# Second layer's gate computed with tokens on partitions, gated and chosen in an earlier order

**Trace summary.** The page is one execution under the profiler, slowest core; times in us unless marked ns, Lnnn a source line. Parts: engine busy times, 40 slices in busy tenths (PEclk is TensorE's granted clock), DMA queues, the critical chain, the costliest instruction groups (busy, mean ns, idle before and its releaser), DMA issues.

```text
span 1656.2 us, 25626 instructions
## 1 busy us (share of the span) xinstructions
PE 1493.5 (90%) x6346; PEld 775.3 (47%) x6347; DVE 922.1 (56%) x2800; ACT 341.3 (21%) x681; POOL 466.6 (28%) x328
## 2 busy tenths in 40 slices
PE   4888999999997895999999379999999999999993
PEld 1334445755454563545544145555555555555551
DVE  6564434233334564537956856666666666666662
ACT  4231211010011222202113122222222222222220
POOL 0000000000000450005221245555545555555553
PEclk9979999999997897999999589999999999999997
DMA  7000001110005355201061037888888999998776
GB/s 252 1 1 1 1 1 51 52 63 16 0 32 184 127 177 183 75 0 47 1 209 50 25 98 200 237 236 205 218 219 234 261 296 254 298 278 197 198 200 106
DMA packets 142161, 218.79 MB, mean 132 GB/s; under 512 B 12099, under 2 KB 82586, under 8 KB 141755
## 3 DMA queue, kind: packets, MB, share of 16 engines
q1 hardware_dynamic: 113676, 148.68, 27.8%
q0 software_dynamic: 28432, 69.42, 19.3%
HBM read 178.41 MB, written 45.83 MB: 135 GB/s over the span
## 4 chain that ended last, share of the span: by engine, by line
PE 86%; DVE 6%; issue 2%; ACT 1%; DMA 1%; DVEq 1%; SPq 1%; POOL 0%; POOLq 0%; ACTq 0%
PE ps L1927 25%; PE ps L1833 14%; PE ps L1943 13%; PE ps L1760 8%; PE ps L1911 3%; PE ps L2063 3%; PE ps L2015 2%; PE ps L2017 2%; PE ps L1935 2%; PE ps L2156 2%; PE ps L1902 2%; PE ps L1805 1%; PE ps L1791 1%; DVE H L1394 1%; PE ps L1994 1%
## 5 line engine op out<-in xcount | busy, mean ns | idle before, releaser
L1927 PE MATMUL ps<-AT,T 128*128 x872 | 395.1, 596 | 1.0 <-ACT T L832 0.9
L1927 PEld LDWEIGHTS ps<-AT,T 128*128 128x128 f32 x872 | 158.3, 192 | 159.5 <-issue 159.5
L1943 PE MATMUL ps<-AT,T 128*128 x432 | 203.3, 593 | 0.0
L1144 DVE TENSOR_TENSOR T<-W 125x1280 bf16<-125x1280 bf16 x113 | 168.6, 1492 | 0.0
L731 POOL DMA_INDIRECT out<-T,W x54 | 86.9, 1609 | 149.1 <-DVE T L1181 139.1
L731 POOL DMA_INDIRECT layer_norm_rows<-T,W x54 | 85.6, 1586 | 131.8 <-DVE T L1181 124.6
L1833 PE MATMUL ps<-W,T 128*125 128x512 f32 x240 | 109.4, 611 | 2.8 <-DVE T L1597 2.3
L1393 DVE TENSOR_SCALAR H<-H,X 125x125 f16<-125x125 f16 x207 | 52.5, 254 | 105.3 <-PE ps L2063 97.6
L838 ACT ACTIVATE T<-ps 128x256 f32<-128x256 f32 x109 | 41.7, 383 | 335.3 <-PE ps L1927 335.3
L743 POOL CAST H<-cols 125x80 bf16<-125x80 f32 x1 | 0.3, 318 | 390.8 <-PE ps L1760 390.8
L701 POOL DMA_INDIRECT T<-layer_norm_rows,W x56 | 93.5, 1669 | 41.2 <-DVE W L1164 25.0
(11 more groups left out here) (375 smaller groups left out, 2186.6 us busy)
## 6 DMA issues: line engine op xcount, KB each, us to landing
AT<-in_w SPq DMA_DIRECT2D x192, 512.0 KB, 6.3
layer_norm_rows<-XN SPq DMA_DIRECT2D x20, 224.0 KB
W<-in_w1e SPq DMA_DIRECT2D x8, 512.0 KB, 4.3
W<-in_w2e SPq DMA_DIRECT2D x8, 512.0 KB, 6.0
X<-in_x SPq DMA_DIRECT2D x10, 250.0 KB
layer_norm_rows<-in_zeros_d SPq DMA_DIRECT2D x9, 256.0 KB, 6.0
T<-in_x SPq DMA_DIRECT2D x10, 224.0 KB
XN<-expert_rows SPq DMA_DIRECT2D x10, 224.0 KB
```

The lines of the kernel that those rows point to most:

```text
L1144: V.tensor_tensor(m.hot[j], m.iota128.rearrange("p (a s) -> p a s", a=1).to_broadcast([NP, NT, SB]), m.shifted[j].rearrange("p (t a) -> p ...
L1927: last = mm(p, xt_[j][:, k * 128:(k + 1) * 128], weights(e, k * m.width, m.width), start=(m.gated and k == 0), stop=(k == KD - 1))
L1943: last = mm(psum[B_Y[j]][:, :], htb[j][:, c * 128:(c + 1) * 128], weights(e, KD * m.width + c * D, D), start=(c == 0), stop=(c == 1))
```

**Timings so far.**

| what | value |
|---|---|
| median of 3 executions | 1655.9 us (1652.23 to 1659.72) |
| profiled execution, its own time | 1658.05 us |
| its span | 1656.2 us |
| mean granted TensorE clock | 0.949 |
| busy: TensorE, VectorE, ScalarE, GpSimd | 90%, 56%, 21%, 28% |
| chain that ended last, TensorE's share | 86% |
| the products "out" and "gcn" (L1833), their share of that chain | 14% |
| the block loop's expert products (L1927, L1943), their share of it | 25%, 13% |

**Computes.**

```python
xn = _layernorm(x, axis=-1)
x = x + _L1_gnn_ref(xn, ...)[...] + _L1_mix_ref(xn[None], ...)[0]        # aggregate + attention, with its own norm
x = x + _L1_ffn_ref(_layernorm(x, axis=-1)[None], ...)[0]

def _gate(x2, gate_w, gate_b):            # 64 experts, 8 groups of 8, 4 groups kept, 8 experts kept
    scores = jax.nn.sigmoid(x2 @ gate_w.T)
    s = (scores + gate_b).reshape(T, G, E // G)
    group_scores = jax.lax.top_k(s, 2)[0].sum(-1)
    top_groups = jax.lax.top_k(group_scores, TOPK_G)[1]
    ...
    idx = jax.lax.top_k(s, K)[1]
    w = jnp.take_along_axis(scores, idx, axis=1)
    w = w / w.sum(-1, keepdims=True) * SCALE
    return (w, idx)
...
    pos = (jnp.cumsum(oh, axis=0) * oh).sum(-1) - 1      # rank of a token in its expert
    xb = jnp.zeros((E, CAP, DIM)).at[flat_e, pos].set(x_rep, mode='drop')
    h = silu(einsum(xb, w1)) * einsum(xb, w3)
    y = einsum(h, w2) ... weighted by w, summed over the 8 choices
```

**Modification.** The gate product swaps its operands: the turned rows (125 tokens) are loaded as weights and the 64 columns of the gate's matrix are streamed, four pairs for each tile, so that the scores come out with tokens on partitions. ScalarE takes the sigmoid straight from there into the scores; the turning of the scores and its copy are gone. The order is new on all engines: part 0 is turned and gated before the "gcn" products of part 1, the ranks of part 0 come before part 1's turning, and the ranks of part 1 before that of part 2. VectorE chooses part 0 ahead of finishing part 1, and part 1 ahead of finishing part 2. GpSimd splits part 0's weights between its multiplications by gamma.

```diff
             def gates(b):
+                t0, t1 = TB[b]
                 p = take(act, ("gate", b))
-                cn = (TB[b][1] - TB[b][0]) * NP
-                nc.scalar.activation(gate_cols[:, 0:cn], p[0:E1, 0:cn], ACT.Sigmoid).then_inc(act_used, 1)
-
-            def scores(b):
-                t0, t1 = TB[b]
-                p = take(act, ("score", b))
-                nc.scalar.activation(score[:, E1 * t0:E1 * t1], p[0:NP, 0:E1 * (t1 - t0)], ACT.Copy
+                nc.scalar.activation(score[:, E1 * t0:E1 * t1], p[0:NP, 0:E1 * (t1 - t0)], ACT.Sigmoid
                                      ).then_inc(act_used, 1)
 
             mean_free(XN, yr, 0, u_ready)
             mean_free(XN, X, 0, xn_ready)
+            turned_part(0)
             mean_free(XN, yr, 1, u_ready)
-            turned_part(0)
+            gates(0)
             mean_free(XN, X, 1, xn_ready)
-            gates(0)
-            scores(0)
             turned_part(1)
             gates(1)
             mean_free(XN, yr, 2, u_ready)
-            scores(1)
             mean_free(XN, X, 2, xn_ready)
             turned_part(2)
             gates(2)
-            scores(2)
             block_loop(m1)
...
             mixed(*TB[0])
             finished(*TB[0])
             mixed(*TB[1])
+            choose(0)
             finished(*TB[1])
-            choose(0)
+            weigh(0)
             mixed(*TB[2])
-            weigh(0)
             keep(0)
+            choose(1)
             finished(*TB[2])
-            choose(1)
             weigh(1)
             keep(1)
             choose(2)
...
-                for k in range(KD):
-                    last = mm(p[0:E1, 0:(t1 - t0) * NP], gwv[:, k, :], XNT[:, k, t0 * NP:t1 * NP], start=(k == 0),
-                              stop=(k == KD - 1))
-                last.then_inc(product_done, 1)
-
-            def turn_scores(b):
-                ...
+                for t in range(t0, t1):
+                    for k in range(KD):
+                        last = mm(p[0:NP, E1 * (t - t0):E1 * (t - t0 + 1)], XNT[:, k, t * NP:(t + 1) * NP],
+                                  gwv[:, k, :], start=(k == 0), stop=(k == KD - 1))
                 last.then_inc(product_done, 1)
...
-            for t0, t1 in TB[:2]:
+            def tiles(product, t0, t1):
                 for t in range(t0, t1):
-                    out_tile(t)
-                for t in range(t0, t1):
-                    gcn_tile(t)
+                    product(t)
+
+            tiles(out_tile, *TB[0])
+            tiles(gcn_tile, *TB[0])
+            tiles(out_tile, *TB[1])
             gate(0)
-            out_tile(NT - 2)
-            turn_scores(0)
-            out_tile(NT - 1)
+            tiles(gcn_tile, *TB[1])
+            tiles(out_tile, *TB[2])
+            ranks(m1, ("pos", 0), *TB[0], S_LAST)
             gate(1)
-            ranks(m1, ("pos", 0), *TB[0], S_LAST)
-            gcn_tile(NT - 2)
-            turn_scores(1)
-            gcn_tile(NT - 1)
+            tiles(gcn_tile, *TB[2])
+            ranks(m1, ("pos", 1), *TB[1], S_LAST + 1)
             gate(2)
-            turn_scores(2)
-            ranks(m1, ("pos", 1), *TB[1], S_LAST + 1)
             load_and_table(m1, "1", S_LAST + 2, lambda: ranks(m1, ("pos", 2), *TB[2], None))
```

More of the change, by code:

```diff
@@ L234, in turned_and_gated, with tiles @@
         pr.add(("gate", b), "act")
-    for t0, t1 in TB[:2]:
+    def tiles(name, t0, t1):
         for t in range(t0, t1):
-            pr.add(("out", t), "dve")
-        for t in range(t0, t1):
-            pr.add(("gcn", t), "dve")
+            pr.add((name, t), "dve")
+    tiles("out", *TB[0])
+    tiles("gcn", *TB[0])
+    tiles("out", *TB[1])
     turned_and_gated(0)
-    pr.add(("out", NT - 2), "dve")
-    pr.add(("score", 0), "act")
-    pr.add(("out", NT - 1), "dve")
+    tiles("gcn", *TB[1])
+    tiles("out", *TB[2])
+    pr.add(("pos", 0), "dve")
     turned_and_gated(1)
[L246 to L249, removed]
+    tiles("gcn", *TB[2])
+    pr.add(("pos", 1), "dve")
     turned_and_gated(2)
-    pr.add(("score", 2), "act")
-    for key in (("pos", 1), ("load1",), ("pos", 2), ("table1",)):
+    for key in (("load1",), ("pos", 2), ("table1",)):
         pr.add(key, "dve")
@@ L511, in gps_kernel @@
         gs_, g8_, gm_ = (SM[0:NP, 1024 + 80 * i:1104 + 80 * i] for i in range(3))
-        gate_cols = T2[0:E1, 0:500]
         kept_, sel_ = T2[0:NP, 640:1280], T2[0:NP, 1280:1920]
@@ L771, in _, with by_gamma, split @@
             pool.wait_ge(L["gamma"], 16)
[L772 to L776, removed]
+            def by_gamma(t0, t1):
+                for t in range(t0, t1):
+                    pool.wait_ge(u_ready, t + 1)
+                    nc.gpsimd.tensor_tensor(XN[0:NP, t, :], XN[0:NP, t, :], gammab, ALU.mult).then_inc(ug_ready, 1)
+            def split(b):
                 pool.wait_ge(gates_in, b + 1)
-                gate = sel_cols(t0, t1)
-                parts = [m1.routes[:, :, t0:t1, i] for i in range(3, 6)]
+                gate = sel_cols(*TB[b])
+                parts = [m1.routes[:, :, TB[b][0]:TB[b][1], i] for i in range(3, 6)]
                 for i in range(3):
@@ L786, in _ @@
                         pool.wait_ge(gates_split, 5 * b + 2 * i + 2)
+            by_gamma(0, TB[1][1])
+            split(0)
+            by_gamma(*TB[2])
+            split(1)
             block_loop(m1, (rows_out, 16 * 4 * NT))
@@ L1642, in choose @@
                     dve.wait_ge(L["gb"], 16)
-                dve.wait_ge(act_used, pr.used(("score", b))[1])
+                dve.wait_ge(act_used, pr.used(("gate", b))[1])
                 link(V.tensor_tensor(by_tile(sc), by_tile(score[:, wide]),
```

**Effect.** Run time stayed within half a per cent, up by 0.35%.

The changed kernel takes 1663.0 us in the median of 22 executions (1659.47 to 1665.77), the kernel before 1656.8 us beside it (22 executions). The ratio is 1.0035, with a 95% interval of 1.0027 to 1.0043, so the change costs 4.5 to 7.1 us. The profiled execution has a span of 1662.0 us, against 1656.2 us.

A forecast was written before the change was run, and what follows sets the result against it. TensorE's products were taken to bound the stage up to 913.0 us, then a serial chain to the block loop. Minus 3.9 us at the end and plus 2.5 us before it gave about minus 1.4 us: 1654.5 us, range 1648 to 1661.

The forecast's parts named there:

- What goes from the path at the end: Between the last gate product and the last choice: only a sigmoid of about 0.4 us would remain, minus 3.9 us.
- The price of the gate's weight loads: TensorE's gate of four tiles: 32 matmuls with own loads, 0.11 to 0.25 us each, 3.5 to 8 us per gate.
- The slow way that the prediction named: Weight loads don't overlap, both early gates grow 4 us and more, VectorE's choices queue: about 1664 us; slower had chance 0.06.
- The end of part 1's gate: Part 1's rows come about 9 us later, so its turning and gate end at 905 to 911 us, against 904.9.
- The step that failed: Last two aggregate products overlap VectorE's choice of part 1, 7 us; last finish moves minus 1 to plus 5.5, likelier plus 2.5.
- the products that the prediction took for the bound: TensorE's products up to 913.0 us, ahead of the last finish, claimed to bound the stage with little idle.

**Why the prediction was wrong.**

The forecast was no change to speak of, 1654.5 us in a range of 1648 to 1661; the kernel became slower by 0.35% (0.27% to 0.43%), to 1663.0 us.

- **The main cause.** VectorE's finish of the last part now stands behind its choice of part 1. That choice can't start when the sigmoid is done, for VectorE is still held in the norm of part 2's attention rows, whose root ScalarE issues only behind that same sigmoid: a wait of 7.7 us in the first profile and 5.4 us in a second. The root stood behind that sigmoid before, too, but there the choice of part 1 came after the finish, and the wait was 0.97 us. The last finish thus starts 6.3 to 7.3 us after its last product, and, from the common start of the third group of products, at 64.0 us (TensorE at full clock) to 66.3 us, against 56.4 us in the kernel before. With that root put ahead of the sigmoid, and nothing else, the wait fell to 0.27 us and the kernel took 1654.5 us, no slower than before (ratio 0.9989, 0.9975 to 1.0002). With the choice put back behind the finish instead, and part 1's ranks behind the last gate, it took 1659.0 us, not clearly slower than before (ratio 1.0010, 0.9995 to 1.0025).
- **What goes from the path at the end: right.** The prediction took 3.9 us off, as the choice of the last part needs only a sigmoid after its gate. From the end of the gate's row to that choice it was 4.4 us before and is 0.35 us now: minus 4.0 us. Another 1.4 us, not foreseen, came from the finish itself: from its start to the centring of the rows it takes 6.2 us instead of 7.6 us, as VectorE's two additions in it take 0.69 and 0.67 us, where beside GpSimd's split they took 1.52 and 1.26 us.
- **The price of the gate's weight loads: at its lower end.** The prediction gave 0.11 to 0.25 us for each of 32 matmuls; at full clock it was 0.115 us, 3.67 us for a gate against 3.54 us. The old form of the gate in the new order was as slow as the changed kernel (1664.3 us, with waits of its own for the turning of the scores), and the new form in the old order took 1658.7 us, ratio 1.0004 (0.9988 to 1.0020). The slow way that the prediction named, loads that don't overlap, would have come to 1664 us, but that isn't how this time came about.
- **The end of part 1's gate: right.** It was put at 905 to 911 us and came at 906.8 us at full clock and 910.0 us at the lower one.
- **The step that failed** is the next one: the last two products follow, 7 us, "while VectorE chooses part 1 for as long", so that the last finish would start at 912.5 to 919 us, likelier 2.5 us later than before. Two terms of it were mis-sized. The choice started 4.1 us after the end of the sigmoid (907.25 to 911.36 us in the profile at full clock), not at once: a table load of 1.28 us, the root, the rest of the norm and the keep of part 0 came first. The prediction put this way at nothing, though it could be read beforehand: in the trace of the kernel before, the chain that ended last ran from this sigmoid through the load, the root, the norm and VectorE's weighing and keep to the last finish at 913.42 us, and only 0.4 us ahead of that ended the products that the prediction took for the bound; the diff puts the choice into that chain. And the choice took 9.5 us, not 6.7 us: a tensor_scalar in it took 1.91 us and a tensor_tensor 1.43 us, where in the choice of part 0, with GpSimd idle, they had taken 0.18 us and 0.42 us; beside them ran the last copy of GpSimd's split and its multiplication by gamma. 4.1 us and 2.8 us are 6.9 of the 7.3 us. So the finish came 7.6 us later at full clock, and 9.9 us with the lower one, instead of 2.5 us; 5.4 us of it came back at the end, which leaves plus 2.2 to plus 4.5 us in the traces.
- **The clock: not in the prediction.** In the first profile the granted clock was 1.00 up to the gate of part 1 and 0.60 in it, after a stretch in which TensorE was busy 2.8 of 5.15 us, waiting for rows that VectorE finished later than before. That is a mean of both levels, 2.4 and 1.2 GHz. The same work took 5.94 us instead of 3.68 us, and as the sigmoid, the root and the choice hang on it, 2.2 us of that reached the end. In a second profile, with the same stretch ahead of it, the clock stayed at 1.00. Of the five profiles with this stretch, two had the lower clock, so the stretch alone doesn't explain it; what does is open.
- **What stays open.** Counted to the first expert product, the traces hold 2.3 us (full clock) to 4.5 us (the lower one) of the loss, the times 4.5 to 7.1 us. The start of the stage itself differs by more than that from one profile to the next (the third group of products starts at 854.4 to 861.7 us in the eight profiles), so single executions can't settle it. Only the profiled executions show their stages, so how often the lower clock strikes, and whether something outside this stage costs the rest, isn't settled.

**What to carry to other kernels.**

When work is moved ahead on one engine, walk the in-order queues of all the others too: here a 0.2 us root that nobody had moved stood behind a sigmoid, as before, and held VectorE for 5.4 to 7.7 us where it had held it for 0.97 us, with a choice of 9.5 us now queued behind it and ahead of the finish. Read the chain that ended last before the change, and see what the new order puts into it. A consumer whose input comes early is no gain if it stands in the queue in front of work that the end waits for; place it where its own inputs are all there, or behind the finish. And price a step by what runs beside it: a choice of four tiles took 6.7 us with GpSimd idle and 9.5 us beside its split and its multiplication.

**What the runs showed of the hardware.**

VectorE's instructions suffer from GpSimd's selectively. While GpSimd ended its split (L781) and multiplied f32 rows (L774, 919.39 to 921.87 us in the changed kernel), a tensor_scalar of 125x32, from 918.78 us on, took 1.91 us instead of 0.18 us and a tensor_tensor of 125x256 behind it took 1.43 us instead of 0.42 us:

```profile
918.65 1.03 POOL L781 CAST T<-T 125x256 bf16<-125x256 f32 x1
919.39 2.48 POOL L774 TENSOR_TENSOR XN<-XN,SM 125x512 f32<-125x512 f32 x2
```

The kernel before already had such rows: a tensor_scalar of 125x4 beside L774 took 1.19 us at 909.22 us and 0.17 us at 928.88 us, with GpSimd idle. Being beside it does not stretch every one: with the root ahead, the same tensor_scalar of 125x32 took 0.18 us at 912.54 us, within the row of the multiplication (911.34 to 913.85 us), and only the tensor_tensor behind it took 1.37 us. The 32 maxima of the choice took 2.27 us beside GpSimd's split, as they did with GpSimd idle. The Trainium skill, "SBUF — State Buffer", section "Who interferes with whom", says that VectorE and GpSimd share one pair of ports, that a tensor_scalar in a two-port mode and a tensor_tensor with two inputs in SBUF contend for it, and that the other side then blocks for a whole instruction; the trace agrees, with those two lines stretched and the maxima, with one input, not. Whether this tensor_scalar runs in a two-port mode, no row shows.

Narrow f32 matmuls with a weight load each go at 0.115 us a pair (128 rows, 125 columns of weights, 64 streamed) at the full granted clock, and 3.59 us for 16, 0.22 us a pair, at half of it (0.50). A pair at full clock thus costs less than either duration in the rows (189 and 292 ns): loads and matmuls overlap.
